# Unrolling the table loop of a graph-and-mix layer's opening and moving index work into it

### What is the reference?

```python
xn = layernorm(x)                               # rows of 256
# graph attention, 8 heads of 32
hh = (xn @ W).reshape(n, 8, 32)
s_src, s_dst = einsum(hh, a_src), einsum(hh, a_dst)
e = exp(leaky_relu(s_src[src] + s_dst[dst]) - segment max over dst)
gnn = elu(layernorm(segment_sum(hh[src] * e / denom[dst], dst) + xn) * gamma + beta)
# mix: h = logmap0(proj(xn)) scales each row by a function of its norm
qkv = batchnorm(h @ w_qkv) over all rows; ...; attention; residual projection
x = x + gnn + mix
x = x + ffn on the top half of rows (router weights, gelu)
```

### Which lines change?

The table loop is unrolled on all engines. In each turn projections and transposes alternate tile by tile; TensorE transposes the normalised rows themselves (before, ScalarE copied them first); ScalarE takes the products out of PSUM (before, VectorE); the table rows have two buffers instead of one, and the normalised rows are stored four tiles at a time in the loop. VectorE works out the norms, the mark counts and the sum rows between the turns. SyncE loads the windows of the boundary tiles, four per turn (before, ScalarE loaded them in the next block). The clear of `sde` moves to the start, and several index buffers move out of `sde`. In the next block the column sums are taken by matmul from the normalised rows, with the row scale broadcast as the stationary operand (before: rows scaled by VectorE, multiplied by ones), and the boundary rows are done between the thirds of it. The mix weights' loads and their clears wait for the second of three boundary groups. GpSimd's second gather group comes behind its additions, and part b of the mix's first block comes ahead of the first edge step's scores.

```diff
@@ prologue: SyncE
-            def body(i):
-                proj_out.wait(sp, i, U)
-                rows = bass.ds(i * (U * P), U * P)
-                sp.dma_start(L["table_d"][rows, :].rearrange("(u p) d -> p u d", p=P), trow).then_inc(stored.sem, 16)
-            turns(sp, TURNS, body)
-
-            sp.wait_ge(xn_ready, NTP)
-            sp.dma_start(L["xn_d"].rearrange("t p d -> p t d"), xn).then_inc(written, 16)
+            def boundary_windows(i):
+
+                for n in range(U * i, min(U * i + U, NX)):
+                    t = sp.value_load(L["tau_i"][0:1, n:n + 1], min_val=0, max_val=NTL - 1)
+                    sp.dma_start(L["x_dst"][n // NC][:, (n % NC) * P:(n % NC + 1) * P],
+                                 A["windows"][bass.ds(t, 1), :].to_broadcast([P, P])).then_inc(L["x_dst_in"][n // NC], 16)
+
+            sp.wait_ge(index_stored, 16 * (H + 1))
+            sp.wait_ge(marks_stored, 16)
+            sp.wait_ge(index_mm, RANK_T)
+            sp.wait_ge(index_set, TAU)
+            for i in range(TURNS):
+                boundary_windows(i)
+                sp.wait_ge(xn_ready, U * i + U)
+                sp.dma_start(L["xn_d"][U * i:U * i + U].rearrange("t p d -> p t d"), xn[:, U * i:U * i + U, :]).then_inc(written, 16)
                 proj_out.wait(sp, i, U)
-                rows = bass.ds(i * (U * P), U * P)
+                sp.dma_start(L["table_d"][i * U * P:(i + 1) * U * P, :].rearrange("(u p) d -> p u d", p=P),
+                             trow[:, i % 2 * U:i % 2 * U + U, :]).then_inc(stored[i % 2].sem, 16)
@@ GpSimd
+            nc.gpsimd.memset(L["sde"][:, :], 0.0).then_inc(const_set, 1)
...
-            g.wait_ge(index_set, FREE)
-            nc.gpsimd.memset(L["sde"][:, :], 0.0).then_inc(sde_zero, 1)
-            g.wait_ge(sde_zero, 1)
+            g.wait_ge(const_set, 6)
@@ VectorE
-            def body(i, more=True):
-                if more:
-                    normalise(i + 2)
-                for u in range(U):
...
-                    nc.vector.tensor_copy(trow[:, u, :].rearrange("p (h r) -> p h r", r=ROW)[:, :, 0:HD + 1],
-                                          q[:, 0:SUM].rearrange("p (h r) -> p h r", h=H))
...
+            def compare_marks(j, op, to):
+
+                t = slice(j * G, (j + 1) * G)
+                v.wait_ge(marks_in[j], 16 * G)
+                ch.do(vec.tensor_tensor(seen, marks[:, t, :], n2[:, t].unsqueeze(2).to_broadcast([P, G, P]), op))
+                ch.do(vec.reduce_sum(to[:, t], seen, mybir.AxisListType.X))
...
             normalise(0)
             normalise(1)
-            turns(v, TURNS - 2, body)
-            body(TURNS - 2, False)
-            body(TURNS - 1, False)
+            for i in range(TURNS):
+                if i + 2 < TURNS:
+                    normalise(i + 2)
+                if i == 0:
+                    norms()
+                    node_marks()
+                elif i == 1:
+                    log_scale()
+                if 1 < i < 12:
+                    j, second = (i - 2) // 2, i % 2
+                    compare_marks(j, ALU.is_equal if second else ALU.is_gt, there if second else above)
+                if i == 11:
+                    sum_rows()
+            end_rows()
...
-            for j in range((NT + 1) // G):
-                t = slice(j * G, (j + 1) * G)
-                v.wait_ge(marks_in, 16 * (NT + 1))
-                for op, to in ((ALU.is_gt, above), (ALU.is_equal, there)):
-                    ch.do(vec.tensor_tensor(seen, marks[:, t, :], n2[:, t].unsqueeze(2).to_broadcast([P, G, P]), op))
-                    ch.do(vec.reduce_sum(to[:, t], seen, mybir.AxisListType.X))
@@ ScalarE
-            def rows(i):
...
-                    nc.scalar.activation(xr[:, u, :], xn[:, bass.ds(t, 1), :].rearrange("p o d -> p (o d)"),
-                                         ACT.Copy).then_inc(xr_ready.sem, 1)
...
+            def rows(i, u):
+
+                t, q = U * i + u, proj_bank[u]
+                proj_ready.wait(s, i, u + 1)
+                if u == 0 and i > 1:
+                    stored[i % 2].wait(s, i // 2 - 1, 1)
+                act(trow[:, i % 2 * U + u, :].rearrange("p (h r) -> p h r", r=ROW)[:, :, 0:HD + 1],
+                    q[:, 0:SUM].rearrange("p (h r) -> p h r", h=H), ACT.Copy)
+                act(sd[:, t, :], q[:, SUM:SUM + H], ACT.Copy).then_inc(proj_out.sem, 1)
...
+            for i in range(TURNS):
                 for u in range(U):
...
+                    rows(i, u)
+                    if i < TURNS - 1:
+                        turned(i + 1, u)
+                if i == 0:
+                    s.wait_ge(ratio, 1)
+                    act(sc[:, 8, :], sc[:, 7, :], ACT.Ln).then_inc(logged, 1)
@@ TensorE
+            for i in range(TURNS):
                 for u in range(U):
...
+                    project(i, u)
+                    if i < TURNS - 1:
+                        turn(i + 1, u)
@@ Mix.dve_start
+        between()
...
-        turns(v, NT // BLK, h)
-        h(NT // BLK, (0,))
...
         hc(NT // BLK, (0,))
-        between()
@@ Mix.pe_start
-        turns(pe, NT // BLK, colsum)
-        colsum(NT // BLK, (0,))
+        third = -(-NT // 3)
+        for t in range(NT):
+            if t % third == 0:
+                between(t // third)
+            scale = self.sc[:, 1, t:t + 1].to_broadcast([P, P])
+            mm(pb[0][:, 0:D], scale, self.xn[:, t, :], start=t == 0, stop=t == NT - 1)\
+                .then_inc(self.h_used.sem, 1)
@@ edges_and_mix
-            MIX.loads(sp)
             load_mask(0)
             sp.wait_ge(x_built, 1)
             load_dst(0)
+            sp.wait_ge(x_built, 2)
+            MIX.loads(sp)
...
-            MIX.pool_start()
...
             gather(0)
-            gather(1)
+            g_.wait_ge(x_built, 2)
+            MIX.pool_start()
             g_.wait_ge(x_used, 3)
...
+            gather(1)
             gather(2)
...
+            for p in range(4):
+                MIX.dve_b(v, ch, 0, p)
+            v.wait_ge(x_added, NX)
             one_hot(0, 0)
             scores(0, 0, 0)
...
-            for p in range(4):
-                MIX.dve_b(v, ch, 0, p)
             ch.loop()
```

More of the change, by code:

```diff
@@ L53 @@
 KSEL = N // 2 - 1
+X_AT = 14784
 assert NC * SE >= E and TP * 8 == NTL and TP <= P and NTP * P == 512 * NB and TA == NB
@@ L166, in build @@
         xn = r1[:, 0:NTP * D].rearrange("p (t d) -> p t d", d=D)
+        MIX_END = 4049
+        x_dst = [v.bitcast(I32) for v in (rS[:, MIX_END:MIX_END + NC * P], rS[:, 0:NC * P], ring[:, X_AT:X_AT + NC * P])]
+        x_dst_in = [sem(f"x_dst_in{j}") for j in range(3)]
         class Area:
@@ L199, in prologue @@
     wa_tmp = area.take(D)
-    xr = area.take(U, D)
     xnT = area.take(U, D)
-    trow = area.take(U, TAB)
+    trow = area.take(2 * U, TAB)
     sd = area.take(NTP, H)
     stats = area.take(NTP, 6)
+    marks_at = area.at
     marks = area.take(NT + 1, P)
@@ L217, in prologue @@
     tau_p = area.take(NX, dt=I32)
-    assert area.at <= 4 * NC * TAB
+    assert area.at <= X_AT
     area = L["Area"](L["rS"])
@@ L231, in prologue @@
     assert area.at <= 8600
-    area = L["Area"](L["sde"])
-    hist, tot, cum = area.take(NT), area.take(NT), area.take(NT)
+    area = L["Area"](L["r1"][:, NTP * D:])
     T, Tc, Ts, n2 = (area.take(NT + 1) for _ in range(4))
-    prod_i = area.take(NT + 1, dt=I32)
-    gidx = area.take(NT + 1, dt=I32)
-    above, there, row = (area.take(NT + 1) for _ in range(3))
+    gidx = area.take(NT + 1, dt=I32)
+    endrow = area.take(E2)
+    end_cnt, end_c, gstar = area.take(1), area.take(1), area.take(1)
+    assert area.at <= (NT + 1) * TAB - NTP * D
+    row = Ts
+    area = L["Area"](cmp)
+    cum, over = area.take(NT), area.take(NT)
+    above, there = area.take(NT + 1), area.take(NT + 1)
+    area = L["Area"](L["ring"][:, X_AT + NC * P:])
+    prod_i = area.take(NT + 1, dt=I32)
+    hist, tot = area.take(NT), area.take(NT)
+    assert X_AT + NC * P + area.at <= 4 * NC * TAB - NX * H
+    area = L["Area"](L["ring"][:, marks_at:])
+    hits = area.take(NT, E2)
+    area = L["Area"](trow.rearrange("p t d -> p (t d)"))
     end_i = area.take(2 + NS, dt=I32)
@@ L240, in prologue @@
     end_cmp = area.take(NS)
-    end_cnt = area.take(1)
-    end_c = area.take(1)
     endrow_i = area.take(E2, dt=I32)
-    endrow = area.take(E2)
     endseq_i = area.take(E2 + 2, dt=I32)
@@ L247, in prologue @@
     strm = area.take(1 + NS)
-    gstar = area.take(1)
-    over = area.take(NT)
-    hits = area.take(NT, E2)
+    assert area.at <= 2 * U * TAB
     x_in = [sem(f"x_in{j}") for j in range(4)]
@@ L257, in prologue @@
     index_set, index_mm = sem("index_set"), sem("index_mm")
-    HOT, MARK, RANK, MASK, REL, HIST, CNT, GIDX, FREE = 1, 2, 10, 11, 12, 13, 14, 15, 16
+    HOT, MARK, RANK, MASK, REL, HIST, CNT, GIDX, TAU = 1, 2, 10, 11, 12, 13, 14, 15, 16
     HIST_SUM, RANK_T, HIST_CUM, CNT_BC = 1, 2, 3, 4
@@ L261, in prologue @@
     marks_stored = sem("marks_stored")
```

(218 more changed lines are left out.)

47 lines of the change are left out of this document (removed).

### What did one profiled run look like?

The page is one execution under the profiler, slowest core; times in us unless marked ns, Lnnn a source line. Parts: engine busy times, 40 slices in busy tenths (PEclk is TensorE's granted clock), DMA queues, the critical chain, the costliest instruction groups (busy, mean ns, idle before and its releaser), DMA issues. The chain is left out here.

```text
span 2015.9 us, 26865 instructions
## 1 busy us (share of the span) xinstructions
PE 1524.3 (76%) x6004; PEld 1018.5 (51%) x6005; DVE 1562.6 (78%) x2935; ACT 950.3 (47%) x2128; POOL 1071.1 (53%) x1010
## 2 busy tenths in 40 slices
PE   1480774888778788888787877878887178999998
PEld 1360662455545555555555554545554145665666
DVE  5658652789878787787878786969898677898977
ACT  0230002656565555555555555555746344555452
POOL 1701604477767676767676767676770366212210
PEclk9995876999998999999999999999999689999999
DMA  8634612467666666666666666666672543111203
GB/s 229 113 106 146 171 33 69 132 222 248 233 207 226 209 219 216 211 219 209 218 210 219 209 217 211 218 210 222 219 256 105 179 128 104 63 56 38 63 16 131
DMA packets 152363, 338.33 MB, mean 168 GB/s; under 512 B 30100, under 2 KB 110388, under 8 KB 145856
## 3 DMA queue, kind: packets, MB, share of 16 engines
q0 software_dynamic: 42384, 121.60, 21.8%
q10 hardware_dynamic: 20976, 121.38, 16.3%
q1 hardware_dynamic: 88896, 94.27, 14.6%
HBM read 193.52 MB, written 142.83 MB: 167 GB/s over the span
## 5 line engine op out<-in xcount | busy, mean ns | idle before, releaser
L1462 POOL DMA_INDIRECT ring<-table_d,src_sb x800 | 864.7, 1081 | 355.9 <-issue 235.7
L1770 PE MATMUL bank<-ring,rS 128*128 128x264 f32 x1600 | 450.4, 424 | 128.2 <-DVE ring L1559 48.7
L1770 PEld LDWEIGHTS bank<-ring,rS 128*128 128x128 f32 x1600 | 310.3, 204 | 279.9 <-issue 159.2
L1655 ACT ACTIVATE ring<-bank 128x264 f32<-128x264 f32 x800 | 300.2, 392 | 190.7 <-PE bank L1770 167.4
L1559 DVE TENSOR_TENSOR ring<-ring,rS 128x1056 f32<-128x1056 f32 x200 | 251.0, 1255 | 1.5 <-ACT rS L1648 1.5
L2246 PE MATMUL bank<-ring,sde 128*128 128x256 f32 x800 | 183.5, 388 | 10.3 <-ACT sde L2185 10.3
L1296 DVE RECIPROCAL r<-r 128x256 f32<-128x256 f32 x104 | 182.0, 1750 | 2.3
L2232 PE MATMUL bank<-sde,ring 128*128 128x512 f32 (+1 forms) x416 | 176.3, 581 | 4.5 <-ACT sde L2185 3.4
L1246 DVE TENSOR_TENSOR r<-r 128x512 f32<-128x512 f32 x169 | 117.0, 692 | 75.1 <-ACT r L1143 30.3
L2246 PEld LDWEIGHTS bank<-ring,sde 128*128 128x128 f32 x800 | 154.4, 195 | 38.8 <-ACT sde L2185 12.4
L951 PE MATMUL bank<-r,rS 128*128 128x512 f32 x312 | 163.5, 653 | 0.8 <-ACT r L1079 0.7
(11 more groups left out here) (393 smaller groups left out, 2335.5 us busy)
## 6 DMA issues: line engine op xcount, KB each, us to landing
sums_d<-ring ACTq DMA_DIRECT2D x50, 2176.0 KB, 8.4
rS<-rel_dst_d SPq DMA_DIRECT2D x50, 512.0 KB, 4.0
ring<-table_d,src_sb POOLq DMA_INDIRECT x800
table_d<-ring SPq DMA_DIRECT2D x13, 544.0 KB, 3.0
xn_d<-r SPq DMA_DIRECT2D x1, 6656.0 KB
r<-xn_d SPq DMA_DIRECT2D x13, 512.0 KB, 9.4
fx_d<-r ACTq DMA_DIRECT2D x13, 512.0 KB, 7.8
rS<-xn_d SPq DMA_DIRECT2D x12, 512.0 KB, 3.9
```

The source lines that it names most:

```text
L1462: g_.indirect_dma_start(out=rows[:, q, c, :], out_offset=None, in_=L["table_d"], in_offset=bass.IndirectOffsetOnAxis(ap=src_sb[:, t:t + 1] ...
L1655: act(rows[:, q, c, :].rearrange("p (h r) -> p h r", r=ROW)[:, :, 1:ROW], Z[z_of[q * NC + c]].rearrange("p (h r) -> p h r", h=H), ACT.Copy ...
L1770: mm(Z[z_of[n]], S[:, k % 2, e, :], rows[:, q, c, :].rearrange("p (h r) -> p h r", r=ROW)[:, :, 1:ROW], start=True, stop=True)\
```

### How long did it take before?

| | |
|---|---|
| median of 3 runs | 2020.09 us (2016.72 to 2022.48) |
| the profiled execution: its time, its span | 2017.65 us, 2015.9 us |
| busy: TensorE, VectorE, ScalarE, GpSimd | 76%, 78%, 47%, 53% |
| loads, index, row moments | 0 to 72 us |
| table loop | 72 to 153 us |
| VectorE alone, then a clear on GpSimd | 153 to 200.5 us |
| next block: first instruction, first column sum | 205.0, 212.9 us |
| centred products | 238 to 269 us |
| boundary rows | 269 to 281 us |
| GpSimd's 48 additions to `sde` | 282.1 to 333.1 us |
| scores of the first edge step | from 344.3 us |

### What did the forecast say?

The prediction took the opening to be bound by one serial chain of phases, each waiting on one engine. 51 us up to the next block plus 27 in it gave 78 off 2020, so 1942 us, between 1924 and 1966.

### Faster or slower?

The kernel now needs 4.1% less time.

The changed kernel takes 1933.88 us (median of 4 runs, 1928.79 to 1936.68), against 2018.4 us for the kernel before beside it: a ratio of 0.959, with a 95% interval of 0.957 to 0.962. In a later set of 13 runs the kernel before took 2013.86 us, so the gain is 80 to 84.5 us. The profiled execution took 1932.93 us, with a span of 1931.2 us.

The account below looks back on a forecast made before the run.

Parts of the forecast that it names:

- The table loop: Opening's unrolled loop: a turn falls from 6.02 to about 5.1 us, limited by TensorE; 13 turns end near 142 us, not 153.
- SyncE close behind: Table loop: SyncE issues four windows per turn at 1.05 us each and two stores, close behind TensorE's limit of about 5.1 us.
- The 4.6: Between table loop and next block: a block change of 4.6 us that stays, with the next block starting near 154 us.
- not faster: Table loop: stores, windows and gathers choke the queues, turns take 12 us, about 2033 us in all; chance of slower 0.03.
- The index tail: Behind the table loop: counts move into the loop, where VectorE's 4.4 us per turn, normalisation included, fits under 5.1.
- Next block: Norms into the loop, boundary rows behind the column sums, no long VectorE wait for GpSimd's additions: together about 27 us less.
- the boundary rows behind the centred products: Next block: boundary rows, from 268.97 to 281 us before, move behind the column sums: minus 12 us.
- VectorE's wait on GpSimd's additions: Next block: the additions end early and the 28.93 us wait goes, about 11 of it not covered by the first block's matmuls.
- The edge loop: Behind the opening: the edge loop keeps its pace and its lead in gathers.
- the first term: Up to the next block's start: table loop and index tail bring it near 154 us instead of 205, 51 us earlier.

### Why was the prediction right, and where its terms were not?

It said 1942 us, the kernel takes 1934. The main cause of the gain is as forecast: some 40 us of index work no longer stand alone on VectorE between the table loop and the next block. With that work put back behind the loop and all else as changed, the next block started at 205.9 us instead of 170.4 (before the change: 205.0), and the time was 1979.6 us in one run instead of 1933.9; 36.0 of these 45.7 us had been lost by the second step of the edge loop, and the rest lay in that loop. The unrolled loop alone brings the block no nearer.

- **The table loop was mis-sized.** The prediction had turns of 5.1 us, limited by TensorE, an end at 142 us and the block at 154 us. After 122 us a turn was 6.7 us, the loop ended at 163.4 us (before: 152.9) and the block started at 170.4. The step that failed is that TensorE limits the turn, with SyncE close behind: SyncE was costed as four windows at 1.05 us and two stores, about 5 us. The rows show 4.25 us of windows, 0.94 of stores and another 1.1 to 1.5 us ahead of each turn's first window, in series, which adds up to the turn of 6.7. With window addresses that need no register read, and transfers as many and as large, a turn was 4.3 us, the block started at 147.6 us and the time was 1913.2 us. So the reads on the queue that also carries the stores cost 20.7 us, a quarter of what the change gained. The loop was 21 us late, but the block only 16: the prediction allowed 12 us from the loop's end to the block (7 for the last store, 4.6 for the change of block) and it took 7.0. The 4.6 did not appear: with the index work back behind the loop, the block started 0.53 us after VectorE's last instruction.
- **Queues.** From 92 to 122 us the DMA engines were 0.88 busy, a table store took up to 17.1 us to land, and ScalarE waited up to 11.5 us for a row buffer. This is the prediction's way to "not faster" (every turn choked by stores, windows and gathers, 12 us instead of 5.1), and it took place, but in one turn only, of 13.0 us from table store to table store.
- **The index tail fits into the loop**, as predicted: VectorE was done 27.85 us before the last rows came, and the loop's end was nearly the same (163.9 us against 163.4) without the counts in it.
- **Next block: 27 us predicted, 33.8 measured** (162.2 to 128.3 us from its start to the second edge step). To the first centred product it gained 4.2 (3.5 predicted); the boundary rows behind the centred products, 12.2 us (12 predicted), are gone from there but cost 4.5 among the column sums, which by themselves gained more. Behind them it gained another 17.5 where 11 were predicted for VectorE's wait on GpSimd's additions. That wait was worth more than it was priced at: VectorE came to the mix's first squares 33.5 us behind the centred products, and before, 52.0 us behind the boundary rows, 18.5 more. The additions now end at 247 us, ahead of the squares at 263.7. Part b of the mix ahead of the first scores would nearly have covered them even in their old place: with the boundary rows put back behind the centred products, the additions ended at 287 us and VectorE waited only 1.93 us for them; it waited 9.41 us for the second gather group instead, which comes behind them.
- **The edge loop was predicted unchanged** and was 16.0 us shorter between the second and the 50th step; 14.8 of these lie in nine steps, the first of nine turns of four steps. Such a step took 29 to 31 us where the granted clock fell to 0.63 or less, and 26.7 or 26.8 us where it stayed at 1.00; five of nine were short in the changed kernel's trace, none before. The kernel before with a delay of under 2 us ahead of its first step had two short ones in its trace and the same median (2014.5 against 2013.9 us). That these steps go with the clock is shown. Whether the changed kernel meets the lower clock less often in every execution, and why, is open: each kernel has one trace, and the kernel before took 2018.4 us in one set of runs and 2013.9 in another.

Sum: 34.6 (up to the next block's start) + 33.8 (next block) + 16.3 (edge loop and behind) = 84.7 us of span, where 51 + 27 + 0 was predicted. The total came out well partly by luck: the 16 us that the first term fell short were made up by 7 us more in the next block and 16 in the edge loop, which were not foreseen.

### What carries over to other kernels?

When work is moved into a loop, add up each queue as well as each engine: an in-order queue that reads a register for every transfer delays the stores behind it, and these hold the buffers. Serial work on one engine with nothing beside it was the surest gain here: nearly its whole length came off (35.5 of 39 us), because the loop that took it in had that much idle time on that engine. Compare two traces at a few marks along the chain, not only at the end, or a change of clock in untouched code is taken for the work of the change.

### What was not expected of the hardware?

- Reading a window's number into a register and issuing its load took 1.05 us in a row of them, of which the DMA issue is 0.35. With constant addresses, and the DMA engines 0.91 to 0.95 busy, the issue itself took 0.8 us in the median of the last 16. In the changed kernel one table store's issue took 4.3 us, where the median was 0.5, in the stretch where the stores landed late. That busy DMA engines lengthen the issue is likely, but no run shows it apart from how closely the issues follow one another.
- In the first step of each of these nine turns of the edge loop ScalarE has 5.1 to 6.6 us without an instruction and without a wait that the profile shows, and TensorE pauses 3.6 to 5.1 us behind it. The granted clock fell after some of these pauses and not after others of the same length: one of 3.63 us lay in a step of 26.8 us, one of 3.62 in a step of 30.6. The Trainium skill's page "TensorE: Matmul & The Clock Gate", in the section on what it calls the HAM clock gate, says that the same kernel shows different numbers of slow matmuls from run to run, because the monitor does not start with the kernel. The traces fit that, though no run here shows the monitor itself: a pause's length alone does not decide, and in the same loop 0 to 5 of the nine steps kept the full clock, by the trace.
